# Attention results kept straight from PSUM, sums in a ring of their own, reciprocals per half pair

**Profile.** How to read it: one execution, slowest core, us unless ns; L and a number is a source line. 1 busy time by engine, 2 the same in 40 slices (tenths; PEclk the granted TensorE clock), 3 DMA queues, 4 the chain that set the end, 5 groups by cost and what they waited for, 6 DMA issues and landing times. The chain is left out here.

```text
span 2007.1 us, 51428 instructions
## 1 busy us (share of the span) xinstructions
PE 1523.3 (76%) x19477; PEld 1304.2 (65%) x19477; DVE 1278.6 (64%) x4640; ACT 951.7 (47%) x1918; POOL 728.0 (36%) x553
## 2 busy tenths in 40 slices
PE   4688888888728878777556899699971688888757
PEld 4677777777627767656445667488861576766645
DVE  7788888888766566656446665344445646766644
ACT  4633333333426667766414235244431557767651
POOL 3600000000040556666523012355533126766754
PEclk9855555555668998988785589799985798989888
DMA  2000000000034867676142204322226377566631
GB/s 78 3 4 4 4 4 4 4 4 4 27 111 143 231 141 152 137 139 122 24 137 66 75 25 166 113 64 65 65 83 186 97 174 191 135 148 140 128 68 56
DMA packets 67950, 176.83 MB, mean 88 GB/s; under 512 B 15832, under 2 KB 45512, under 8 KB 64972
## 3 DMA queue, kind: packets, MB, share of 16 engines
q1 hardware_dynamic: 62332, 160.69, 33.0%
q0 software_dynamic: 5376, 12.85, 2.2%
HBM read 95.84 MB, written 67.42 MB: 81 GB/s over the span
## 5 line engine op out<-in xcount | busy, mean ns | idle before, releaser
L888 POOL TENSOR_TENSOR l_arena<-l_arena,l_arena 98x784 fp32r<-98x784 f32 x192 | 355.2, 1857 | 191.1 <-PE l_ps L994 106.1
L434 PE MATMUL gru_ps_r<-gru_hp,gru_wp 128*128 128x16 f16 x3920 | 200.4, 176 | 70.4 <-DVE gru_hp L406 69.6
L993 PE MATMUL l_ps<-l_arena,l_arena 128*33 128x196 f32 x768 | 171.6, 274 | 77.7 <-DVE l_arena L1138 61.7
L1158 DVE TENSOR_REDUCE l_ps<-l_ps 98x4 f32<-98x784 f32 x192 | 187.4, 976 | 58.7 <-PE l_ps L957 58.4
L434 PEld LDWEIGHTS gru_ps_r<-gru_hp,gru_wp 128*128 128x128 f16 x3920 | 150.8, 105 | 92.0 <-DVE gru_hp L406 90.0
L837 POOL MEMSET l_arena<- 32x6272 f32 x2 | 10.6, 5320 | 514.3 <-POOLq L45 514.3
L1138 DVE COPY l_arena<-l_ps 33x392 f32<-33x392 f32 x192 | 106.6, 555 | 138.2 <-DMA sums<-l_arena 72.3
L434 PE MATMUL gru_ps_n<-gru_hp,gru_wp 128*128 128x16 f16 x3920 | 191.2, 174 | 0.0
L1095 ACT ACTIVATE l_arena<-l_ps 2x392 fp32r<-2x392 f32 x192 | 94.2, 491 | 168.2 <-PE l_ps L966 165.6
L994 PE MATMUL l_ps<-l_arena,l_arena 128*33 128x196 f32 x768 | 168.3, 269 | 0.0
L489 ACT ACTIVATE gru_tr<-gru_ps_r,gru_unscale 128x32 f32<-128x32 f32 x196 | 56.5, 288 | 220.2 <-PE gru_ps_r L434 220.2
(11 more groups left out here) (343 smaller groups left out, 4529.5 us busy)
## 6 DMA issues: line engine op xcount, KB each, us to landing
l_arena<-qk SPq DMA_DIRECT2D x48, 588.0 KB
qk<-l_arena SPq DMA_DIRECT2D x48, 392.0 KB, 8.0
rel<-l_arena SPq DMA_DIRECT2D x24, 686.0 KB
l_arena<-rel SPq DMA_DIRECT2D x24, 686.0 KB
l_arena<-x SPq DMA_DIRECT2D x32, 294.0 KB, 6.1
qk<-l_arena SPq DMA_DIRECT2D x12, 784.0 KB, 14.3
l_arena<-l_arena SPq DMA_DIRECT2D x192, 49.0 KB
l_arena<-in_experts_dram SPq DMA_DIRECT2D x8, 1152.0 KB, 7.8
```

The costliest lines, as they stand in the source:

```text
L434: last = pe.matmul(out[:, b, B * m:B * m + B], wp[:, wi, g, m, :], hp[:, b, part, B * k:B * k + B], start=False, stop=True, skip_group_che ...
L888: pool.tensor_tensor(pl[:TH, g % 2, :, :], p32[:TH, g % 2, :, :], ph[:TH, g % 4, :, :].bitcast(f32), ALU.subtract).then_inc(pl_ready, 1)
L993: pe.matmul(out, vs[:, 2 * b + keys, head, :], ph[:, g % 4, head, cols], start=keys == 0, stop=False)
L1158: dve.tensor_reduce(m, ps[:TH, S_BANK:S_BANK + 2, :TB].rearrange("p c (h k) -> p c h k", h=2), AXIS.X, ALU.max).then_inc(mx_ready, 1)
```

**Timings so far.**

| what | before |
| --- | --- |
| median of the timed runs | 2007.45 us |
| the profiled execution: time / span | 2008.94 / 2007.1 us |
| granted TensorE clock, mean | 0.771 of full |
| PE / DVE / ACT / POOL busy, whole span | 76 / 64 / 47 / 36% |
| L1138, copies of the result, busy (192) | 106.6 us |
| L1138, VectorE idle before it, put down to DMA sums<-l_arena | 72.3 us |
| L993, TensorE idle before it, put down to L1138 | 61.7 us |
| L1138, first and last start | 685.5 and 1947.8 us |
| second attention layer, one plain step without a stall | 2.08 us |
| DMA packets in all | 67950 |

**Task.**

```python
attn = einsum('bnqd,bnkd->bnqk', q, k) * scale + (rel_h[..., :, None] + rel_w[..., None, :])
attn = softmax(attn, axis=-1)
out = einsum('bnqk,bnkd->bnqd', attn, v)
out = out.transpose(0, 2, 1, 3).reshape(b, h, w, c)
return out @ proj_w.T + proj_b
```

**Patch.** The two heads' results are accumulated in the same 196 columns of the bank. For this each head's tile of values has 66 columns: head 0's high and low parts in columns 0 to 31, head 1's in 32 to 63, ones in column 64 or 65, zero elsewhere. VectorE copies rows 0 to 63 straight to their kept rows, and rows 64 and 65 (the sums) into a ring of four slots, which one DMA per two images stores. The values' tile holds 8 images instead of 16 and is split in four operations per four images, for the images two steps on. Sums are loaded, inverted and stored per half pair (12 times a layer), the reciprocals are stored by halves, and the spread rows are loaded in two DMAs, the first after 11 of the 12 half pairs.

```diff
-    LOADS, SLOTS = 4, 3
+    LOADS, SLOTS = 4, 4
-        o = arena.place(AT_W, SLOTS, 2, TB)
+        ring = arena.place(AT_W, SLOTS, TB)[:2]
-        vs = arena.place(AT_VS, 2 * B, 2, 33, dt=f32r)
+        vs = arena.place(AT_VS, B, 2, 66, dt=f32r)
...
-                def store_products(g):
+                def store_sums(g):
                     p, b = divmod(g, B)
-                    sp.wait_ge(o_ready, g + 1)
-                    slot, row = g // 2 % SLOTS, 64 * (p % 2)
-                    cols = slice((b - 1) * T, (b + 1) * T)
-                    for head in range(2):
-                        sp.dma_start(o_quad[p // 2][row + 32 * head:row + 32 * head + 32, cols], o[0:32, slot, head, :]).then_inc(o_free[slot], 16)
-                    sp.dma_start(sums_dram[2 * p:2 * p + 2, cols].rearrange("(a h) n -> a h n", a=1), o[32:33, slot, :, :]).then_inc(o_free[slot], 16)
-
-                def load_sums(p):
+                    sp.wait_ge(sums_kept, g + 1)
+                    slot, col = g // 2 % SLOTS, (b - 1) % (B // 2) * T
+                    sp.dma_start(sums_dram[p, b // (B // 2), :, col:col + TB], ring[:, slot, :]).then_inc(sums_free[slot], 16)
+
+                def load_sums(h):
                     for slot in range(SLOTS):
-                        sp.wait_ge(o_free[slot], 48 * len([u for u in range(B // 2 * (p + 1)) if u % SLOTS == slot]))
-                    if p:
-                        sp.wait_ge(rec_low, p)
+                        sp.wait_ge(sums_free[slot], 16 * (h + 1))
+                    if h:
+                        sp.wait_ge(rec_low, h)
...
+                def load_spread(half):
+                    sp.wait_ge(rec_stored, 16 * (2 * PAIRS - 1 + half))
+                    cols = slice(half * N // 2, (half + 1) * N // 2)
+                    sp.dma_start(spread[:, cols].bitcast(f32), rec_dram[half].rearrange("a h n -> (a h) n").bitcast(f32)).then_inc(spread_in[half], 16)
...
                     if g >= 0 and g % 2 == 1:
-                        store_products(g)
-                    if i >= B and b == 7:
-                        load_sums(p - 1)
-                    if i >= B and b == 14:
-                        store_reciprocals(p - 1)
+                        store_sums(g)
+                    if i >= 14 and i % 8 == 6:
+                        load_sums((i - 14) // 8)
+                    if i >= 21 and i % 8 == 5:
+                        store_reciprocals((i - 21) // 8)
...
-                load_sums(PAIRS - 1)
-                store_reciprocals(PAIRS - 1)
-                sp.wait_ge(rec_stored, 16 * PAIRS)
-                sp.dma_start(spread[:, :].bitcast(f32), rec_dram.rearrange("a h n -> (a h) n").bitcast(f32)).then_inc(spread_in, 16)
+                store_reciprocals(2 * PAIRS - 2)
+                load_sums(2 * PAIRS - 1)
+                sp.wait_ge(t_summed, IMAGES)
+                load_spread(0)
+                store_reciprocals(2 * PAIRS - 1)
+                load_spread(1)
...
+                    for head in range(2):
+                        pool.tensor_copy(place(head, 0), whole(head)).then_inc(vh_ready, 1)
+                    for head in range(2):
+                        pool.wait_ge(vh_ready, 2 * n + head + 1)
+                        pool.tensor_tensor(place(head, 1), whole(head), place(head, 0).bitcast(f32), ALU.subtract).then_inc(vl_ready, 1)
...
-                    if g % 4 == 2 and g + 6 < IMAGES:
-                        split_values((g + 6) // B, (g + 6) % B // 4)
-                    if g >= B and g % B == 15:
-                        split_reciprocals(g // B - 1)
-                split_reciprocals(PAIRS - 1)
+                    if g % 4 == 2 and 6 <= g < IMAGES - 2:
+                        split_values((g + 2) // 4)
+                    if g >= 17 and g % 8 == 1:
+                        split_reciprocals((g - 17) // 8)
...
                     if g >= 1:
-                        pe.wait_ge(o_ready, g)
+                        pe.wait_ge(o_kept, g)
+                        pe.wait_ge(sums_kept, g)
+                    out = ps[:66, O_BANK, :T]
                     for head in range(2):
-                        out = ps[:33, O_BANK, head * T:head * T + T]
                         for keys in range(2):
                             cols = slice(keys * T, keys * T + T)
-                            pe.matmul(out, vs[:, 2 * b + keys, head, :], ph[:, g % 4, head, cols], start=keys == 0, stop=False)
-                            last = pe.matmul(out, vs[:, 2 * b + keys, head, :], pl[:, g % 2, head, cols], start=False, stop=keys == 1)
+                            values = vs[:, 2 * (g % 8) + keys, head, :]
+                            pe.matmul(out, values, ph[:, g % 4, head, cols], start=head == 0 and keys == 0, stop=False)
+                            last = pe.matmul(out, values, pl[:, g % 2, head, cols], start=False, stop=head == 1 and keys == 1)
...
                 def keep_products(g):
                     p, b = divmod(g, B)
-                    slot = g // 2 % SLOTS
+                    slot, row = g // 2 % SLOTS, 64 * (p % 2)
                     dve.wait_ge(o_summed, g + 1)
+                    if g == 2 * B:
+                        dve.wait_ge(qk_stored[1], 160)
+                    dve.tensor_copy(o_quad[p // 2][row:row + 64, b * T:(b + 1) * T], ps[:64, O_BANK, :T]).then_inc(o_kept, 1)
                     if b % 2 == 0 and g >= 2 * SLOTS:
-                        dve.wait_ge(o_free[slot], 48 * (g // (2 * SLOTS)))
-                    dve.tensor_copy(o[:33, slot, :, b % 2 * T:b % 2 * T + T], ps[:33, O_BANK, :TB].rearrange("p (h t) -> p h t", h=2)).then_inc(o_ready, 1)
+                        dve.wait_ge(sums_free[slot], 16 * (g // (2 * SLOTS)))
+                    dve.tensor_copy(ring[:, slot, b % 2 * T:b % 2 * T + T], ps[64:66, O_BANK, :T]).then_inc(sums_kept, 1)
...
-                    if i >= B and i % B == 15:
-                        reciprocals(i // B - 1)
-                reciprocals(PAIRS - 1)
+                    if i >= 17 and i % 8 == 1:
+                        reciprocals((i - 17) // 8)
+                reciprocals(2 * PAIRS - 1)
```

More of the change, by code:

```diff
@@ L607 @@
 AT_W = AT_REL + 2 * 28 * 56
-AT_WO = AT_W + max(2 * (QUADS * CB * 128 + CB * C), 3 * 2 * TB)
+AT_WO = AT_W + 2 * (QUADS * CB * 128 + CB * C)
 AT_VS = AT_WO + 2 * QUADS * C
@@ L661, in attention_layer @@
         pick = s.sb("pick", [2 * HEADS, QUADS, 128], f32r)
-        sums = s.sb("sums", [TH, 64])
-        rec_parts = s.sb("rec_parts", [TH, 2, 64], f32r)
+        sums = s.sb("sums", [TH, 32])
+        rec_parts = s.sb("rec_parts", [TH, 2, 32], f32r)
         mt, ones_at = s.sb("mt", [128, 4, 2], bf16), s.sb("ones_at", [128, TH], bf16)
@@ L680, in attention_layer @@
         x_ready, x_copied, t_summed, p_high, p_ready, pl_ready = (s.sem(n) for n in "x_ready x_copied t_summed p_high p_ready pl_ready".split())
-        o_summed, o_ready, o_free = s.sem("o_summed"), s.sem("o_ready"), [s.sem(f"o{n}_free") for n in range(SLOTS)]
-        sums_in, rec_stored, spread_in = s.sem("sums_in"), s.sem("rec_stored"), s.sem("spread_in")
+        o_summed, o_kept, sums_kept, sums_free = s.sem("o_summed"), s.sem("o_kept"), s.sem("sums_kept"), [s.sem(f"sums{n}_free") for n in range(SLOTS)]
+        sums_in, rec_stored, spread_in = s.sem("sums_in"), s.sem("rec_stored"), [s.sem("first_spread_in"), s.sem("second_spread_in")]
         rec_ready, rec_high, rec_low, pick_ready = (s.sem(n) for n in "rec_ready rec_high rec_low pick_ready".split())
@@ L777, in load_sums @@
-                def load_sums(p):
-                    for slot in range(SLOTS):
-                        sp.wait_ge(o_free[slot], 48 * len([u for u in range(B // 2 * (p + 1)) if u % SLOTS == slot]))
-                    if p:
-                        sp.wait_ge(rec_low, p)
[L782 to L786, removed]
+                    sp.wait_ge(sums_kept, g + 1)
@@ new lines, in store_sums @@
+                    slot, col = g // 2 % SLOTS, (b - 1) % (B // 2) * T
+                    sp.dma_start(sums_dram[p, b // (B // 2), :, col:col + TB], ring[:, slot, :]).then_inc(sums_free[slot], 16)
+                def load_sums(h):
+                    for slot in range(SLOTS):
+                        sp.wait_ge(sums_free[slot], 16 * (h + 1))
+                    if h:
+                        sp.wait_ge(rec_low, h)
+                    sp.dma_start(sums[:, :], sums_dram[h // 2, h % 2].rearrange("h (c n) -> (h c) n", n=32)).then_inc(sums_in, 16)
@@ L787, in store_reciprocals @@
+                def store_reciprocals(h):
+                    p, half = divmod(h, 2)
+                    sp.wait_ge(rec_low, h + 1)
+                    sp.dma_start(rec_dram[half, :, 2 * p:2 * p + 2, :].rearrange("a h (c n) -> (h c) a n", n=32).bitcast(f32),
                                  rec_parts[:, :, :].bitcast(f32)).then_inc(rec_stored, 16)
+                def load_spread(half):
+                    sp.wait_ge(rec_stored, 16 * (2 * PAIRS - 1 + half))
```

(82 more changed lines are left out.)

**Outcome.** Faster: a run takes 4.2% less time than it did.

| what | before | after |
| --- | --- | --- |
| median of the timed runs | 2006.45 us (2004.25 to 2008.76, 4 runs) | 1920.54 us (1919.37 to 1923.45, 4 runs) |
| ratio, 95% interval | | 0.9577 (0.9551 to 0.9603) |
| profiled execution: span | 2007.1 us | 1917.6 us |
| granted TensorE clock, mean | 0.771 | 0.788 |
| loop of the first attention layer, first to last reduction | 296.6 us | 261.8 us |

The kernel became 85.9 us faster, outside the forecast range and nearly twice the forecast gain. The loops gave 34.8 + 36.6 = 71.4 us and their ends 9.7 + 9.6 = 19.3 us, together 90.7 us, where the span of the profiled executions fell by 89.5 us; elsewhere the kernel became 1.2 us longer.

What follows compares the result with a forecast made beforehand. It took each layer's 96-step loop as bound by TensorE and VectorE handing work to each other. Terms -26 - 3 - 6 + 4.5 + 4 = -26.5 us a layer, -53 us in all, gave 1954, set to 1960 us for returning load waits; range 1936 to 1990.

Steps and rivals of the forecast that it cites:

- VectorE's copy waits for its slot, and TensorE passes on 29.7 us of it; 26 us of that go.: Second attention layer's loop: VectorE's result copy waits 34.9 us for ring slots; of TensorE's 29.7 us share, 26 us go.
- SyncE issues the loads earlier, and the queue carries less: another 3 us.: Attention layer's loop: SyncE, no longer held up, issues loads earlier and its queue carries less, saving 3 us a layer.
- The end: about 6 us a layer.: Layer's end, last stores to first spread product: spreading the first half no longer waits for the last reciprocals, saving about 6 us.
- Two copies cost 0.16 us more, hidden in a plain step and paid 28 times with relative positions: 4.5 us.: VectorE in the loop: two smaller copies replace one; plain steps hide the extra, 28 relative-position steps add 4.5 us a layer.
- GpSimd is nearly full; 4 us.: GpSimd in the loop: splitting values in four operations instead of two, perhaps 0.4 us more per four steps, charged 4 us.
- Some of it will come back as load waits.: Attention loops: half a pair would last little longer than its loads take, so the forecast rises from 1954 to 1960 us.
- The rival: Loop: VectorE waits 4 us for sums in some 12 half pairs a layer, GpSimd sets the step: 2020 us; slower 0.06.

**Why the prediction missed the size.**

**Main cause.** The forecast was 1960 us with a range of 1936 to 1990; 1920.5 us were measured. The direction was right and the size was not. The largest single cause found is one that the forecast did not see: a stop of SyncE's queue. In the kernel before, SyncE issued every load and store in order, and at step 14 of each pair it waited for GpSimd's split of the reciprocals, 72.8 us in one layer in six waits of up to 17.7 us. Behind that wait stood the loads of the next pair's second half. Storing the reciprocals eight steps later, with nothing else changed, took the old kernel from 2004.25 to 1954.12 us, 50 us where the whole change gave 86.

The stop is not the whole cause, and its share depends on what stands beside it. Putting that wait alone into the new kernel cost it only 25 to 29 us, so everything else in the change is worth 59 us while the wait is there (2004.25 to 1945.22 us). A likely reason for the overlap is that both make the same loads late. In the second attention layer's last pair but one, those loads were issued 11.5 us after the pair's first reduction in the old kernel, where large stores stood ahead of them, and 8.2 us after it in the new kernel with the wait put back.

**"VectorE's copy waits for its slot, and TensorE passes on 29.7 us of it; 26 us of that go."** All 29.7 us of that wait went. But it was a symptom, not a cause: with a fourth slot in the old kernel the slot wait vanished, TensorE's wait for the loads rose from 11.4 to 46.0 us in the second attention layer, and the kernel took 2008.13 us beside 2004.25. Had the change done only this, the step would have been wrong by all of its 26 us.

**"SyncE issues the loads earlier, and the queue carries less: another 3 us."** This is the step that failed: the term of 3 us a layer held the main cause. The forecast did not ask what SyncE itself waits for. With the store moved out of the way and nothing else changed, the old kernel gained 50 us, 25 a layer. The wait for the loads fell by 4.0 us in that layer, which looks like the 3 us, but much of what late transfers cost stood in the slot wait: with the moved store alone that wait fell from 72.3 to 35.6 us over both layers, with the ring as it was. The lighter queue is a second cause: with two large stores per two images put back, the new kernel took 1942.34 us, 22 us more, 17.7 us of it in the half pairs that also store queries, keys and relative-position rows.

**What a stall leaves behind.** The forecast priced the stalls at the sum of the waits alone. But TensorE's clock fell during a long one, and the matmuls after it were slow. The kernel before, one step's matmuls of one line ahead of a 6.24 us stall and then the same after it (start us, us, engine, line; x4 is four matmuls):

```profile
1857.78 0.53 PE L978 MATMUL l_ps<-l_arena,l_arena 128*98 128x196 f32 x4
...
1876.35 0.87 PE L978 MATMUL l_ps<-l_arena,l_arena 128*98 128x196 f32 x4
```

The loop of the second attention layer in one window of the kernel before, and the same of the kernel after (stretch in us; length; busy us of PE, PEld, DVE, ACT, POOL; granted clock; DMA share; GB/s):

```profile
1643.70:1943.90 300.20, 238.09 (x2072) 200.34 (x2072) 194.64 (x414) 214.47 (x317) 203.32 (x153) 0.89 0.67 145
```

```profile
1600.00:1863.00 263.00, 225.02 (x2068) 188.73 (x2068) 211.41 (x512) 213.82 (x316) 208.67 (x212) 0.97 0.67 149
```

Practically the same number of matmuls kept TensorE busy 13 us less, at a granted clock of 0.97 instead of 0.89. Windows around that one stall in the kernel before, in the same columns:

```profile
1860.00:1865.00 5.00, 4.13 (x40) 3.39 (x40) 3.13 (x8) 3.58 (x7) 4.17 (x5) 1.00 1.00 168
1865.00:1870.00 5.00, 0.00 (x0) 0.00 (x0) 0.04 (x1) 1.51 (x2) 1.34 (x1) 0.79 1.00 164
1870.00:1875.00 5.00, 3.44 (x20) 2.92 (x20) 2.57 (x6) 0.00 (x0) 1.84 (x1) 0.50 0.76 156
1878.30:1885.00 6.70, 6.58 (x66) 5.58 (x67) 5.79 (x13) 6.53 (x10) 6.01 (x6) 1.00 0.91 146
```

The granted clock reads 1.00 ahead of the stall, 0.79 in 5 us in which TensorE did nothing, 0.50 in the 5 us after, and 1.00 again from 1878.3 us; 1.00 is 2.4 GHz and 0.50 is 1.2 GHz. The four matmuls above show it as 0.87 against 0.53 us. The Trainium skill, "TensorE: Matmul & The Clock Gate", section "HAM oscillation — how this bites in real kernels", describes this pattern: a wait for DMA is paid a second time by the matmuls behind it, which start cold. The trace agrees: the wait for this stall led back to a DMA that had not freed a slot, and the four matmuls behind it took 0.87 us at the low clock. The forecast left the term out. How much of the 13 us of busy time a layer reached the kernel's end was not measured.

**"The end: about 6 us a layer."** It gave 9.7 and 9.6 us. The split load of the spread rows gives 4.1 us of it in the second layer (last reduction to first spread product 18.5 us with one load at the end, 14.4 us with two). With only the store of the reciprocals moved, the distance was 22.3 us there, after 24.0 us: nine stores in a row at the end (1947.76 to 1953.23 us in the kernel before) had become three. The 3.8 us between that kernel's 22.3 us and the 18.5 us were not taken apart; one small store instead of three and the shorter reciprocals lie in them.

**"Two copies cost 0.16 us more, hidden in a plain step and paid 28 times with relative positions: 4.5 us."** The size was right, the hiding was not complete. The copies take 0.708 against 0.555 us, 0.15 us more. By the starts of the reductions, the longer steps with relative positions went from 3.75 to 3.94 us (0.19), 5.3 us over the layer's 28. For plain steps the forecast took the mean idle time of 0.3 us as room. A plain step without a stall had less, 0.23 us, and after the change none. One such reduction before, then one after (start us, us; idle time in brackets, where there is any):

```profile
1934.48 0.98 DVE L1158 TENSOR_REDUCE l_ps<-l_ps 98x4 f32<-98x784 f32 x1 [0.23 <-PE l_ps L957]
```

```profile
1853.81 0.98 DVE L1180 TENSOR_REDUCE l_ps<-l_ps 98x4 f32<-98x784 f32 x1
```

About half of the undisturbed plain steps stayed at 2.08 us; the others, this one among them, took 2.19 us. VectorE's idle time before its reductions fell from 30.5 to 11.4 us a layer.

**"GpSimd is nearly full; 4 us."** Right in kind: the split is now two pairs of operations, 2 x (0.292 + 0.440) = 1.46 us per four steps, and GpSimd was busy 17.65 of the 18.22 us of a late half pair (1824.31 to 1842.53 us). The last seven steps, where nothing is loaded, took 15.65 us, and 15.18 us in the old kernel with the moved store: 0.07 us a step, 4 to 5 us over 68 plain steps if all were alike. This is the price of the copies and of GpSimd together; no run parts them.

**"Some of it will come back as load waits."** It did not; they fell. With a fourth slot in the old kernel the loads did take everything back, which shows that the fear was sound for a change that leaves the queue as it is. The rival, sums fetched too late for VectorE and 2020 us, did not come about: VectorE waited for the loaded sums once in the second attention layer, for 2.8 us.

**The account.** This is one order of counting; in another the shares differ, as the wait put back shows. From the old kernel, the moved store gives 50 us (1954). From there to the new kernel with its large stores put back are 12 us (1942), and the ends of the layers shrink by 12.7 us between these two while their loops are equal within 1.3 us (542.8 and 541.5 us, both layers). Taking the large stores out gives the last 22 us (1920.5). What the copies and GpSimd cost lies inside the second of these steps. The ring that no longer waits (35.6 us of slot waits) can have paid for it, as the waits for the loads rose by less (14.4 to 32.4 us); no run tests that balance.

**What to carry to other kernels.**

An engine that issues DMAs in order is an engine with a critical path: read its own waits, and ask of each what loads stand behind it. A wait on a buffer may be the shadow of a late transfer elsewhere; a deeper buffer then only renames it. Count a long stall of TensorE as more than its length, since here the matmuls after it started at the low clock.

**What was not expected of the hardware.**

In the kernel before, a store of 3.1 KB, issued 2.1 us behind two loads of 588 KB each in the same queue, freed its slot 8.8 us after its own issue ended (1861.17 to 1869.96 us). The DMA engines had no room in that stretch: their share reads 1.01, with 156 GB/s moved. The Trainium skill, "DMA: Bandwidth & Descriptors", section "Queues, rings and completion order", says that on each DMA engine descriptors of a ring are consumed in order. The trace fits, in that the small store took as long as 8.8 us behind the loads; it does not show when each load landed, and full DMA engines alone could also have delayed the store.

The price of an issue instruction differed too: the store of the sums took 0.60 us of SyncE's time in the old form, from one partition, and 0.24 us in the new one, from two (medians of 96 each).
